# An image and text encoder with a mixture of experts: tail with tokens on partitions, head's rows copied by VectorE

### What is the reference?

```python
h = concat([patch_tokens(x) @ W + b, txt], axis=1)          # head
a = layernorm(h)
for p in range(16): a = mamba_layer(a, p)                   # nearly all of the time
h = h + rmsnorm(a, final_norm_w)                            # tail: residual
n = layernorm(h)                                            # tail: second norm
scores = sigmoid(n @ gate.T)                                # 16 experts, each takes its top 648 tokens
y = zeros.at[topk_ids].add(expert_mlp(n[topk_ids]) * topk_score)
shared = (silu(n @ Ws_g.T) * (n @ Ws_u.T)) @ Ws_d.T
out = h + y + shared
```

### What was edited?

In the head, VectorE copies every turned sequence from PSUM to h_tok, with tokens on partitions, and SyncE stores that in h_rows instead of x_first. `scores_and_norm` stays with tokens on partitions: ScalarE's squares, VectorE's scaling in place by rms and weight, GpSimd's addition of the residual, VectorE's bn_stats for mean and variance. The normed rows go to n_rows by DMA from there, and are turned to features on partitions by PE, with ScalarE evicting. The matmuls with ones, x_T and the tile of twos go away. In `shared_and_choice` PE no longer adds x_T and no longer turns the normed tokens; VectorE evicts the down product, halving it and adding x_R in the same instruction, one step later than ScalarE did.

```diff
+        h_tok = [sb(f"tok_h{i}", [TS, TPL, H]) for i in range(2)]
...
-                kept = h_rows.rearrange("p (c t) -> p c t", c=2)
-                def store(i):
-                    at = slice(2 * (i - N_EDGE) * L, 2 * (i - N_EDGE + 1) * L)
-                    sp.wait_ge(s_ev, 2 * (i + 1))
-                    sp.dma_start(kept[:, :, at], x_T[:, :, at]).then_inc(s_st, 16)
+                def store(b):
+                    sp.wait_ge(s_kept, b + 1)
+                    sp.dma_start(h_rows[:, b * ROW:(b + 1) * ROW], h_tok[b % 2][:, :, :].rearrange("p c d -> p (c d)")
+                                 ).then_inc(s_st[b % 2], 16)
...
-                        store(i - 2)
-                store(N_EDGE + B // 2 - 2)
-                store(N_EDGE + B // 2 - 1)
-                sp.wait_ge(s_st, 16 * (B // 2))
+                        store(2 * (i - N_EDGE - 2))
+                        store(2 * (i - N_EDGE - 2) + 1)
+                for b in range(B - 4, B):
+                    store(b)
+                for s in s_st:
+                    sp.wait_ge(s, 16 * (B // 2))
...
+                def keep_rows(b):
+                    wait(dve, s_st[b % 2], 16 * (b // 2))
+                    dve.tensor_copy(h_tok[b % 2][:, 0:2, :].rearrange("p c d -> p (c d)"), turned[:, 2 * (b % 2), 0:2 * H])
+                    dve.tensor_copy(h_tok[b % 2][:, 2, :], turned[:, 2 * (b % 2) + 1, 0:H]).then_inc(s_kept, 1)
                 def normalise(b):
-                    dve.wait_ge(s_mom, b + 1)
                     dve.wait_ge(s_rs, b + 1)
...
                         measure(b)
+                        keep_rows(b)
                     if b > 0:
                         normalise(b - 1)
...
+def scores_and_norm(nc, cst, x_R, nrm, h_rows, n_rows, ins, keep):
+    ident, s_tok, s_exp, const = cst["ident"], keep["s_tok"], keep["s_exp"], keep["loads"]
...
+                def load(b):
+                    wait(sp, s_stream, b - RES + 1)
+                    sp.dma_start(res[b % RES][:, :], h_rows[:, b * ROW:(b + 1) * ROW]).then_inc(s_h[b % RES], 16)
+                def store(b):
+                    sp.wait_ge(s_nrm, b + 1)
+                    rows = n_rows[b * L:(b + 1) * L, :].rearrange("(s p) d -> p s d", p=TS)
+                    sp.dma_start(rows[:, :, 0:H], n_tok[b % GS][:, :, :]).then_inc(s_st[b % GS], 16)
+                    sp.dma_start(rows[:, :, H:256], n_tok[b % GS][:, :, 128:H]).then_inc(s_st[b % GS], 16)
...
+                def turn(b):
+                    pe.wait_ge(s_nrm, b + 1)
+                    wait(pe, s_ev, 2 * (b - 1))
+                    for half in range(2):
+                        for c in range(TPL):
+                            mm = pe.transpose(turned(b, half)[:, c * TS:(c + 1) * TS],
+                                              n_tok[b % GS][:, c, half * HC:(half + 1) * HC], ident[0:TS, 0:TS])
+                        mm.then_inc(s_turn, 1)
+                def gate(b):
+                    pe.wait_ge(s_ev, 2 * b + 2)
                     wait(pe, s_ge, b - 3)
...
-                        mm = pe.matmul(total(b), ones96[:, :], x_T[:, c, tokens(b)], start=(c == 0), stop=(c == 1))
-                        mm = pe.matmul(total(b), ones96[:, :], sq_n[b % 2][:, c, :], start=(c == 0), stop=(c == 1))
...
                     for s in range(TPL):
                         at = b * L + s * TS
                         for c in range(2):
                     mm.then_inc(s_gate, 1)
                 pe.wait_ge(s_w, 32)
+                for b in range(B):
+                    turn(b)
+                    if b % GS > 0:
+                        gate(b - 1)
+                    if b % GS == GS - 1:
+                        gate(b)
                 pe.wait_ge(s_sig, 2 * N_G)
                 for s in range(TPC):
                     pe.transpose(ps[:, s // 4, s % 4 * TS:(s % 4 + 1) * TS],
                                  s_tok[:, s, :, :].rearrange("p e c -> p (e c)"), ident[0:TS, 0:TS]).then_inc(s_tr, 1)
...
+            @block.gpsimd
+            def _(pool):
+                for b in range(B):
+                    pool.wait_ge(s_scaled, b + 1)
+                    pool.wait_ge(s_h[b % RES], 16 * (b // RES + 1))
+                    pool.tensor_tensor(row(b), row(b), res[b % RES][:, :], ALU.add).then_inc(s_stream, 1)
...
+                def squares(g):
+                    wait(act, s_sq, g)
+                    for b in range(GS * g, GS * (g + 1)):
+                        for c in range(TPL):
+                            at = b * TPL + c
+                            ins = act.activation(square[:, at % (GS * TPL), :], piece(b, c), ACT.Square, accum_out=ss_x[:, at:at + 1])
+                    ins.then_inc(s_sq, 1)
+                def log_x(g):
+                    act.wait_ge(s_sq, g + 1)
+                    act.activation(group(rs_x, g), group(ss_x, g), ACT.Ln, bias=cst["eps"][0:TS, 0:1], scale=1.0 / H
                                    ).then_inc(s_lnx, 1)
+                def root_x(g):
+                    act.wait_ge(s_lnx, g + 1)
+                    act.activation(group(rs_x, g), group(rs_x, g), ACT.Exp, scale=-0.5).then_inc(s_rsx, 1)
+                def log_n(g):
+                    act.wait_ge(s_mom, GS * (g + 1))
+                    act.activation(group(rs_n, g), moments[:, g * GS * TPL:(g + 1) * GS * TPL, 1], ACT.Ln,
+                                   bias=cst["eps"][0:TS, 0:1]).then_inc(s_lnn, 1)
+                def root_n(g):
+                    act.wait_ge(s_lnn, g + 1)
+                    act.activation(group(rs_n, g), group(rs_n, g), ACT.Exp, scale=-0.5).then_inc(s_rsn, 1)
+                def evict(b):
+                    for half in range(2):
+                        act.wait_ge(s_turn, 2 * b + half + 1)
+                        act.copy(nrm[:, half, b * L:(b + 1) * L], turned(b, half)).then_inc(s_ev, 1)
...
+                squares(0)
+                for k in range(N_G + 3):
                     act.preload_act_table_set(LOG_SET)
+                    if k < N_G:
+                        log_x(k)
+                    if 2 <= k < N_G + 2:
+                        log_n(k - 2)
                     act.preload_act_table_set(MAIN_SET)
+                    if k < N_G:
+                        root_x(k)
+                    if 2 <= k < N_G + 2:
+                        root_n(k - 2)
+                    if k + 1 < N_G:
+                        squares(k + 1)
+                    if 2 <= k < N_G + 2:
+                        for b in range(GS * (k - 2), GS * (k - 1)):
+                            evict(b)
+                            if b > GS * (k - 2):
+                                exp_gate(b - 1)
+                        exp_gate(GS * (k - 1) - 1)
...
-                        dve.scalar_tensor_tensor(out=x_T[:, c, tokens(b)], in0=flipped(b, c), scalar=fw[:, c:c + 1],
-                                                 in1=res[b % RES][:, c, :], op0=ALU.mult, op1=ALU.add).then_inc(s_stream, 1)
...
-                        dve.scalar_tensor_tensor(out=nrm[:, c, tokens(b)], in0=total(b), scalar=-1.0 / H,
-                                                 in1=x_T[:, c, tokens(b)], op0=ALU.mult, op1=ALU.add).then_inc(s_cen, 1)
...
+                def scale(b):
+                    dve.wait_ge(s_rsx, b // GS + 1)
+                    for c in range(TPL):
+                        at = b * TPL + c
+                        ins = dve.scalar_tensor_tensor(out=piece(b, c), in0=piece(b, c), scalar=rs_x[:, at:at + 1],
+                                                       in1=fw[:, :], op0=ALU.mult, op1=ALU.mult)
+                    ins.then_inc(s_scaled, 1)
+                def measure(b):
+                    dve.wait_ge(s_stream, b + 1)
+                    wait(dve, s_mom, b - 1)
+                    for c in range(TPL):
+                        ins = dve.bn_stats(stats[b % 2][:, c, :], piece(b, c))
+                    ins.then_inc(s_stat, 1)
+                    dve.wait_ge(s_stat, b + 1)
+                    for c in range(TPL):
+                        ins = dve.bn_aggr(moments[:, b * TPL + c, :], stats[b % 2][:, c, :])
+                    ins.then_inc(s_mom, 1)
                 def normalise(b):
+                    dve.wait_ge(s_rsn, b // GS + 1)
+                    wait(dve, s_turn, 2 * (b - GS) + 2)
+                    wait(dve, s_st[b % GS], 32 * (b // GS))
+                    for c in range(TPL):
+                        at = b * TPL + c
+                        ins = dve.tensor_scalar(n_tok[b % GS][:, c, :], piece(b, c), moments[:, at, 0:1], rs_n[:, at:at + 1],
+                                                ALU.subtract, ALU.mult)
+                    ins.then_inc(s_nrm, 1)
...
+                for k in range(N_G + 2):
+                    if k < N_G:
+                        for b in range(GS * k, GS * (k + 1)):
+                            scale(b)
+                            if b > GS * k:
+                                measure(b - 1)
```

(126 more changed lines are left out.)

98 lines of the change are left out of this document (3 added, 95 removed).

### What did one profiled run look like?

One profiled execution on the slowest core, in us unless ns is written; L12 is line 12 of the kernel. 1 busy time (PEld: TensorE's weight loads), 2 busy tenths in 40 slices (PEclk: granted clock), 3 DMA queues, 4 the chain that ended last, 5 costly groups with the idle time before them and its releaser, 6 DMA issues. The chain is left out here.

```text
span 13472.1 us, 200925 instructions
## 1 busy us (share of the span) xinstructions
PE 12055.9 (89%) x53560; PEld 6552.2 (49%) x53560; DVE 12559.0 (93%) x7301; ACT 11225.6 (83%) x23472; POOL 12295.6 (91%) x3794
## 2 busy tenths in 40 slices
PE   7888899898989888988988888888898998898899
PEld 5444444444444444444444444444444444444776
DVE  4999999999999999999999999999999999999543
ACT  4988888898888989898998989898988989898311
POOL 3999999999999999999999999999999999999033
PEclk8999999999999999999999999999999999999889
DMA  4555555555555555555555555555555555555122
GB/s 131 161 168 160 167 162 162 167 166 168 163 167 160 165 161 162 166 162 167 163 173 161 169 162 159 166 162 166 161 166 162 165 164 168 165 166 164 43 61 69
DMA packets 794048, 2095.45 MB, mean 156 GB/s; under 512 B 97637, under 2 KB 382501, under 8 KB 791841
## 3 DMA queue, kind: packets, MB, share of 16 engines
q1 hardware_dynamic: 697360, 1689.33, 36.1%
q0 software_dynamic: 95808, 403.86, 15.3%
q10 hardware_dynamic: 720, 0.55, 0.0%
HBM read 1419.42 MB, written 288.73 MB: 127 GB/s over the span
## 5 line engine op out<-in xcount | busy, mean ns | idle before, releaser
L986 POOL TENSOR_TENSOR dbu<-dtu_rep,b_rep 128x1944 f32<-128x1944 f32 x2055 | 9328.6, 4778 | 72.3 <-DMA dtu_rep<-dtu_rows 72.3
L924 DVE TENSOR_TENSOR_SCAN h<-ps,dbu 128x972 f32<-128x972 f32 x4105 | 8668.5, 2160 | 174.9 <-POOL dbu L986 125.1
L702 ACT ACTIVATE ps<-dt_rep,A_cur 128x323 f32<-128x323 f32 x12315 | 5874.4, 520 | 825.9 <-DVE h L924 775.3
L519 PE MATMUL ps<-h,fold 128*32 128x486 f32 x16408 | 3785.8, 582 | 357.9 <-DVE h L932 246.3
L932 DVE TENSOR_TENSOR h<-h,ps 128x1944 f32<-128x1944 f32 (+1 forms) x1795 | 3336.3, 1870 | 52.3 <-PE ps L506 25.6
L995 POOL TENSOR_TENSOR h<-h,c_rep 128x972 f32<-128x972 f32 (+1 forms) x769 | 2712.4, 3527 | 1.7 <-DVE h L924 1.2
L519 PEld LDWEIGHTS ps<-h,fold 128*32 128x32 f32 x16408 | 783.7, 110 | 2331.6 <-issue 1628.9
L603 PE MATMUL ps<-u_raw,w_cv 128*128 128x162 f32 (+7 forms) x8256 | 1800.8, 371 | 2.6 <-ACT terms L746 1.3
L603 PEld LDWEIGHTS ps<-u_raw,w_cv 128*128 128x128 f32 x8256 | 1358.5, 190 | 547.5 <-issue 206.2
L552 PE MATMUL ps<-x_norm,w_z 96*128 96x324 f32 (+1 forms) x4128 | 1053.8, 401 | 279.9 <-ACT x_norm L792 238.0
L590 PE MATMUL ps<-x_norm,w_u 96*128 96x324 f32 (+1 forms) x4144 | 994.7, 383 | 232.0 <-ACT x_R L733 228.3
(11 more groups left out here) (189 smaller groups left out, 11801.6 us busy)
## 6 DMA issues: line engine op xcount, KB each, us to landing
dt_rep<-dt_rows SPq DMA_DIRECT2D x1028, 486.0 KB, 5.2
dtu_rep<-dtu_rows SPq DMA_DIRECT2D x1028, 486.0 KB, 5.2
sums<-terms POOLq DMA_DIRECT2D x258, 972.0 KB, 6.7
b_rep<-b_rows SPq DMA_DIRECT2D x1030, 162.0 KB, 3.5
sums<-sums POOLq DMA_DIRECT2D x258, 486.0 KB, 4.7
dt_rows<-sums SPq DMA_DIRECT2D x258, 486.0 KB, 2.9
dtu_rows<-terms SPq DMA_DIRECT2D x258, 486.0 KB, 3.2
c_rep<-b_rows SPq DMA_DIRECT2D x771, 162.0 KB, 5.5
```

The source lines that it names most:

```text
L519: mm = pe.matmul(y_ps[32 * r:32 * r + 32, half, :], fold[:, :], flat(h, step)[:, half * YW:(half + 1) * YW], start=(s < NR), stop=(s == la ...
L702: ins = act.activation(decay[s % 2][:, it * L + 1:(it + 1) * L], dt_rep[:, s % NR, it, 1:L], ACT.Exp, scale=A_cur[:, it * N + s:it * N + s ...
L924: dve.tensor_tensor_scan(flat(h, s), decay[s % 2], flat(dbu, s), 0.0, ALU.mult, ALU.add).then_inc(s_scan, 1)
L986: pool.tensor_tensor(steps(dbu, s, 2), steps(dtu_rep, r, 2), each(b_rep[:, q, :], 2), ALU.mult).then_inc(s_dbu, 1)
```

### What were the times without the change?

| | us |
|---|---|
| median of 3 runs (lowest to highest) | 13458.04 (13453.06 to 13474.92) |
| the profiled execution, its own time | 13473.85 |
| its span in the profile | 13472.1 |

### What happened to the run time?

The edit hardly moved the run time (-0.45%).

The changed kernel takes 13406.86 us, median of 5 runs (13386.36 to 13412.19), the kernel before 13461.62 us beside it (5 runs): the ratio is 0.9955, with a 95% interval from 0.9941 to 0.9969. In a second set of runs it took 13403.5 us beside 13477.27 us, a ratio of 0.995 (0.9933 to 0.9966). It is faster by 0.45 to 0.5%.

What follows compares the result with a forecast made beforehand. The layers, over nine tenths of the span, were taken as untouched, the change acting in three serial blocks whose lengths add: 13458 - 24 (shared expert) - 32 (scores) + 4 (head) = 13406 us, 8 times in 10 between 13384 and 13432.

Steps and rivals of the forecast that it cites:

- all three terms of the sum: Serial blocks whose lengths add up: shared expert 24 us less, scores 32 us less, head 4 us more.
- The scores, forecast at 32 us less: Scores' block: a chain of hand-overs, no engine its limit; about 130 us before, about 97 after, 32 counted.
- the new form's loop: Scores' block: PE turns and gates four sequences in 14 us; with roots and first normalise, 18 us per group.
- The shared expert, forecast at 24 us less: Shared expert's block: PE has no gap; 0.60 us goes in each of 48 steps, 29 us, of which 24 counted.
- the discount of 5 us: Shared expert: VectorE's added eviction may end its products just after PE asks, so 24 us counted of 29.
- The head, forecast at 4 us more: Head: copies hidden until the patches are done, then lengthening a chain; with a later last store, 4 us more.
- The forecast chain: Head, behind the patches: last sequences wait for VectorE two before; two copies, about 0.8 us together, for some three sequences.
- PE hides the copies until the patches are done: Head: VectorE's copies were to cost nothing while PE still had patches to work on.
- The way to the other side: Scores' loop at some 26 us a group, VectorE setting the shared step: about 13455 us; no chance of its own given.

### Why was the prediction right, and where its terms were off?

The prediction was 13406 us (13384 to 13432), the median is 13406.86. The direction, the places of the gains and their mechanisms were right, but all three terms of the sum were off, and in part they offset each other.

1. **The scores, forecast at 32 us less, fell by 41.4 (140.3 to 98.9 us). This is the main cause of the gain: several groups of sequences are in flight at once, on a PE freed of the sums over partitions.** The claim was that no engine limits the block, that it is a chain of hand-overs, and that the new form's loop takes about 18 us for each group of four sequences; it takes 17.3, where the old chain repeated every 32.7 us. The whole block was forecast at 97 us and took 98.9. The mis-sized step is the length of the block before: I read "about 130 us" from windows of 10 us, but the block begins at 12442.61 with ScalarE's squares and takes 140.3. With the groups of the changed kernel run one after another, the block took 140.0 us and the kernel 13445.41, 42 more than the changed kernel's 13403.5; a group then took 34.0 us. About 5 us of that block are table loads that running serially adds. So staying with tokens on partitions did not shorten a group's chain by more than about 1 us; it is having several groups in flight that shortened the block. That the old layout could not have been overlapped in the same way is not shown. With PE's removed sums over partitions put back into the overlapped form, the block grew by 21.3 us: PE's turns and gates are in the new loop, so the removal of the sums is needed too, and overlap with the sums kept gives only 20.1 of the 41.4 us.

2. **The shared expert, forecast at 24 us less, fell by 28.1 (14.5 in the 30 search steps, 13.6 after).** PE had no gap there, and the products with the residual and the turning back of the normed rows took 0.60 us of each of 48 steps. The step went from 3.94 to 3.37 us. The mis-sized step is the discount of 5 us for VectorE's products coming late: VectorE's product ends 0.58 us before PE's down products begin, and in the 30 search steps PE waited for it 0.4 us in all. With products and turns of the same shapes put back on PE and nothing else changed, the step was 3.94 us and the kernel 13433.88, 30 more than 13403.5: the gain is PE's work, and not that ScalarE was relieved. In that trace some 4 us of it are a clock that rose late, granted 0.50 through the first 12 us of the block, where the changed kernel had 0.82.

3. **The head, forecast at 4 us more, is some 6 us longer by the change.** The forecast chain exists: behind the last patches each sequence waits for the VectorE work of the one two before it, and the two copies add 0.87 us to it. From PE's last patch product to VectorE's last normalisation it takes 13.7 us for 11.0, and the block's end 0.4 us more. The step that failed is "PE hides the copies until the patches are done": VectorE's copies were hidden, but the stores were not. SyncE waits for the copied rows and issues the next load of patches only after them, 2.8 us late; the load also took 7.0 us to land, for 6.3 before, and PE then waits 0.5 to 0.7 us for patches ahead of some of its products. From the second pair of inner sequences to the last patch product that is another 2.7 us (59.3 us for 56.6). With the same stores issued by GpSimd the waits were gone and the stretch took 56.6 us, with landings of 6.2 us; how much of it was the late issue and how much the slower landing stays open. In the first pair of traces 3.0 us more lie ahead of any copy, in when the first patches landed; in another trace of the changed head, of the run with PE's products put back, that stretch began at 76.16 us, for 76.24 before, and the head was 6.0 us longer. In the six traces of the changed head it began between 76.16 and 79.25 us, so one trace of the kernel before can't settle whether the change has a part in that too.

4. **The hit is closer than the sum deserves.** By the blocks the gain is 41.4 + 28.1 - 8.9 = 60.6 us in that pair of traces, 52 were forecast; the two comparisons of whole times gave 55 and 74 us. The layers, 12,285 us that the change doesn't touch, differ by up to 26 us from trace to trace, and that covers the 9 us by which the terms missed. That the median lies within 1 us of the forecast is luck.

5. **The way to the other side did not occur.** It needed a loop of 26 us for each group in the scores' block and VectorE setting the step of the shared expert. The loop took 17.3 us, and PE sets the shared step of 3.37 us.

### What carries over to other kernels?

Where a block is a chain of hand-overs, count how far apart the same instruction of two neighbouring groups lies; here the change of layout paid through more groups in flight, and next to nothing without that. Where one engine has no gap, its work can be priced by start times of neighbouring rows, and moving part of it to an engine that ended 0.58 us ahead cost nothing here. A store that waits for late data, put in front of loads in the order of one issuing engine, delays those loads (here by 2.8 us each). Take the start of a block from its first instruction and not from coarse windows.

### What did the runs show of the hardware?

Adding work to PE cost half of its own length: with the sums over partitions put back in the scores' block of the changed kernel, they were busy for 44.1 us and the block grew by 21.3. From 12500 to 12510 us the changed kernel's PE was busy 5.52 us and granted 0.50 of the clock, the level of 1.2 GHz; with the sums put back it was busy all of those 10 us and granted 0.90 on the mean, most of it at the level of 2.4 GHz, with gates of 1.23 us for 2.22. In the block after it, with PE's products put back in the shared expert, PE was busy through the first 12 us and still granted 0.50. The Trainium skill, "TensorE: Matmul & The Clock Gate", section "Part 1: The HAM clock gate", describes these two levels, with the low one as the default that activity lifts; the trace agrees in the levels.

The stores in the head showed that it can matter which engine issues a transfer: 2.7 us came back with the same transfers issued by GpSimd. The Trainium skill, "DMA: Bandwidth & Descriptors", section "Issuing engines are not separate DMA queues", says that issuing from several engines only saves the time to initiate a transfer. Here SyncE's time for issuing a load was 0.57 us, and what was saved at each load was a wait of 2.8 us for a semaphore in front of it, with 0.8 us less from issue to landing (6.2 for 7.0), so the measurement goes further than the sentence.

A load of ScalarE's tables, two of which lie in each 17.3 us loop, holds the engine for 1.30 us: loaded at 12522.65, the next activation started at 12523.95. The Trainium skill, "ScalarE: Activation LUTs", section "What ACT_TABLE_LOAD costs", gives about 1283 ns for the load, as the trace does, and 1380 ns of drain beside it, which this place does not show.
